# A new order of pieces and engine lists in a fused attention and expert kernel, with the inverse sums widened in four transfers

## Chip, cores and metric

The kernel runs on one core of one Trainium2 chip. The metric is device time in microseconds from launch to end; the time before is the median of three runs. Half a per cent of it is 3.5 us.

## What is computed

For each of 32 sequences of 256 tokens of width 128, in float32:

```python
x = x + attention(layernorm(x), Wq, Wk, Wv, Wo)
x = x + experts(layernorm(x), Wr, br, W1, b1, W2, b2)

def attention(h, Wq, Wk, Wv, Wo):   # 16 heads, q and k 16 wide, v 64 wide
    qf, kf = taylor_exp(q), taylor_exp(k)     # [1, x/d^(1/4), vec(x x^T)/sqrt(2d)]
    A = tril(qf @ kf^T)
    y = A @ v
    z = 1 / (qf . cumsum(kf) + EPS)           # that is, 1 / the row sums of A
    return (y * z) @ Wo

def experts(h, ...):                # the 2 best of 8, chosen by the first token of each sequence
    h = gelu(h @ W1[e] + b1[e]); o = h @ W2[e] + b2[e]; return sum(o over the two) / 2
```

The product of two Taylor features is a square: with t = q.k / sqrt(d), A = ((t + 1)^2 + 1) / 2. The kernel computes this square instead of the 273 features; the factor of a half cancels with z.

## The kernel before

The work is a software pipeline over sequences. In iteration b it has six parts at work, each on another sequence: the first norm (b + 2), q and k (b + 1), scores and v (b), the row sums (b - 1), the rest of attention (b - 2) and the experts (b - 3). Iterations -2 to 4 and 29 to 34 are written out, 5 to 28 run in a loop of two.

Every engine has a list of its own that gives its order in an iteration, written out by hand, and semaphores between them. TensorE (PE) goes through `SLOTS` (line 48):

- `s0` to `s3`: scores of two pairs of heads each (lines 846 and 849). 64 rows of the array are used by each head of a pair, 64 x 128; a tiled form.
- `y0` to `y3`: weighted values of two pairs (line 866), 64 columns for each head, 128 x 64; tiled. They share one PSUM tile, `ps_y`, so each waits for the `normalise` of the one before.
- `rowsum` (line 893): sums over keys with 32 columns, 128 x 32; tiled.
- `q`, `k` (916), `v0` to `v3` (927), `xT` (903), `x2T` (946), `wo` (938, the output projection), `up` (959), `down` (968): the whole array. `router` (952) is a matmul with one column.

All but s and y take turns in three PSUM banks; `take` waits until the third piece before in that order has been read. For `wo` that piece is `v2`, read by `copy_v(2)`; for `xT` it is `up`, read by the GELU; for `up` it is `k`, read by `low_part("k")`.

ScalarE (ACT) squares the scores (`square(p)`, line 489), makes the fp16 high parts of q, k and y (`high_part`, `high_y`, lines 503 and 496) and copies v out of PSUM (`copy_v`, line 511). VectorE (DVE) adds one to the squares (`add_one`, 656), adds keys for the row sums (`add_keys`, 662), subtracts the high parts (`low_part`, `low_y`, 668 and 701), multiplies y by z (`normalise(g)`, 694), norms, takes the reciprocal of the row sums (765 and 768), and chooses the experts (726 to 730). GpSimd (POOL) masks the squares, takes the inverse root of the variances and copies the chosen experts' weights.

The SP queue carries all transfers. Two detours go through memory: q and k are stored and loaded again as stacks (lines 344 and 359), and z, 32 numbers on each of 128 partitions, is stored (line 382) and loaded as `z_wide`, repeated over 64 partitions for each head of a pair, 1 MB (line 392). `normalise(g)` waits for both transfers of `z_wide`:

```python
reach(dve, z_widened, times(32, b, -1))
reach(dve, pv_done[g], b - 1)
dve.tensor_tensor(y_sb[:, 2 * g:2 * g + 2, :], ps_y[:, :, :], z_wide[:, 2 * g:2 * g + 2, :],
                  ALU.mult).then_inc(y_normed[g], 1)
```

Of the kernel before, what the change touches and what calls it, by code (L numbers as in the profile page):

```python
# [157 lines left out]
def block_kernel(nc, x, wq, wk, wv, wo, wr, br, w1, b1, w2, b2, out):  # L158
# [22 lines left out]
    with ExitStack() as ctx:  # L181
# [3 lines left out]
        def sem(name):  # L185
# [113 lines left out]
        sums_loaded, denom_done, z_done, z_out, z_widened = (  # L299
            sem(n) for n in ("sums_loaded", "denom_done", "z_done", "z_out", "z_widened"))  # L300
# [22 lines left out]
        def _(sp):  # L323
# [37 lines left out]
            def run(it):  # L361
                b, nxt = it.b, 1 - it.parity

                if SUM in it.parts:
                    reach_apart(sp, rowsum_copied, b + 0, w_loaded["q"])
                    for i in range(2):
                        sp.dma_start(sums[i * DV:(i + 1) * DV, :],
                                     rowsum[0::COPIES, i * L:(i + 1) * L].rearrange("g (c n) -> g c n", n=T * H)
                                     ).then_inc(sums_loaded, 16)
                if isinstance(b, int) and b == 0:  # L370
                    load_rest()
                if HEAD in it.parts:
                    store_parts(b, 0, "q")
                    store_parts(b, 1, "k")
                    reach_apart(sp, s_done[PAIRS - 1], b + 0, w_loaded["q"])
                    stack(b, 0, "q", nxt)
                if isinstance(b, int) and b == 1:
                    sp.dma_start(x_res[:, :, :], x_v[0]).then_inc(x_res_loaded, 16)
                if SUM in it.parts:
                    reach_apart(sp, z_done, b + 0, w_loaded["q"])  # L380
                    reach_apart(sp, z_widened, times(32, b, -1), w_loaded["q"])
# [15 lines left out]
                if EXP in it.parts:  # L397
                    reach_apart(sp, y_out_done, b - 2, w_loaded["q"])
                    sp.dma_start(out_v[batch(b) - 3], y_out[:, :, :]).then_inc(stored, 16)
# [74 lines left out]
        def _(act):  # L474
            def run(it):
# [40 lines left out]
                if it.attends:  # L516
                    square(0)
                if isinstance(b, int) and b == 2:
                    act.wait_ge(rest_loaded, 16 * 6)
                    b2_flat = b2_half[:, :, :].rearrange("p e d -> p (e d)")  # L520
                    nc.scalar.activation(b2_flat, b2_flat, ACT.Copy, scale=1.0 / TOP).then_inc(b2_halved, 1)
                if HEAD in it.parts:
                    high_part("q", 0)
# [14 lines left out]
                if it.attends:  # L538
                    square(2)
                if OUT in it.parts:  # L540
                    high_y(1)
                if VAL in it.parts:
                    copy_v(0)
                if it.attends:
                    square(3)
                    square(4)
                if EXP in it.parts:
# [6 lines left out]
                if VAL in it.parts:  # L554
                    copy_v(1)
                if OUT in it.parts:
                    high_y(2)
                if it.attends:
                    square(5)
                if VAL in it.parts:  # L560
                    copy_v(2)
                if OUT in it.parts:
                    high_y(3)
                if it.attends:
                    square(6)
                    square(7)
                if NORM in it.parts:
                    reach(act, unit_done["xT"], b + 3)
                    reach(act, unit_done["v3"], b + 1)
                    nc.scalar.activation(xT_hi[par][:, :], ps("xT")[:, 0:L], ACT.Copy).then_inc(xT_hi_done, 1)  # L570
                if VAL in it.parts:
                    copy_v(3)
# [4 lines left out]
        def _(dve):  # L577
# [67 lines left out]
            def run(it):  # L645
# [58 lines left out]
                if b == -2:  # L704
                    maxima(0)
                if EXP in it.parts:
                    reach(dve, unit_done["x2T"], b - 3)
                    norm(x1, mv2, rstd2, rstd2_done, xn2, xn2_done, b - 2)
                if b == -1:
                    maxima(1)  # L710
                if HEAD in it.parts:
                    low_part("q", 0)
                if isinstance(b, int) and b == 0:
                    maxima(2)
                if it.attends:
                    add_one(0)
                    add_one(1)
                if OUT in it.parts:
                    normalise(0)
                if b == -1:  # L720
                    scale_weights(1)
# [9 lines left out]
                if isinstance(b, int) and b == 0:  # L731
                    scale_weights(2)
                if it.attends:
                    add_keys(0)
                if OUT in it.parts:
                    low_y(0)
                    normalise(1)
# [6 lines left out]
                if b == -2:  # L744
                    scale_weights(0)
# [4 lines left out]
                if b == -1:  # L750
                    finish_scales(1)
                if OUT in it.parts:
                    normalise(2)
                if isinstance(b, int) and b == 0:
                    finish_scales(2)
                if it.attends:
                    add_one(3)
                if b == -1:
                    split_weights("v")
                if it.attends:  # L760
                    add_one(4)
                if SUM in it.parts:
# [11 lines left out]
                if isinstance(b, int) and b == 1:  # L774
                    split_weights("o")
                if OUT in it.parts:
                    low_y(2)
                    low_y(3)
                if b == -2:
                    finish_scales(0)  # L780
                if it.attends:
                    add_one(5)
# [4 lines left out]
                if b == -2:  # L787
                    split_weights("q")
                if it.attends:
                    add_one(6)  # L790
                    add_one(7)
# [9 lines left out]
                if it.attends:  # L801
                    add_keys(2)
                    add_keys(3)
                if b == -2:
                    split_weights("k")
# [219 lines left out]
```

## Time and profile before

| | us |
|---|---|
| median of three runs | 702.74 (700.33 to 703.0) |
| the profiled execution | 703.33 |
| its span, first to last instruction | 701.6 |
| busy: PE, DVE, ACT, POOL | 644.5, 592.0, 448.2, 342.0 |

The profile is of one execution. Times in it are microseconds from the start of the span; an "idle before" names what ended an engine's idle time. PE's matmuls are pipelined, so the distance from start to start tells what one costs, not its duration.

### The profile page before, as it was taken

How to read it: one execution, taken by the hardware profiler on the slowest of the kernel's cores; microseconds unless marked ns; L12 is line 12 of the kernel's file. 1: busy time of each engine (PE TensorE's matmuls, PEld its weight loads, DVE VectorE, ACT ScalarE, POOL GpSimd, SP SyncE). 2: the span in 40 equal slices, each digit the busy share in tenths (PEclk: the TensorE clock that was granted, in tenths of full speed). 3: DMA queues.
4: the chain of work that ended last, by engine and by line, in shares of the span. 5: the costliest groups of instructions: out<-in, count | busy, mean ns of one | idle time of the engine just before them, and what ended most of it. 6: DMA issues, size and time to landing. Idle time of an engine off the chain costs nothing. (4 is left out here: it accounts for less than half of the span.)

```text
span 701.6 us, 19833 instructions
## 1 busy us (share of the span) xinstructions
PE 644.5 (92%) x6473; PEld 406.3 (58%) x6473; DVE 592.0 (84%) x1481; ACT 448.2 (64%) x739; POOL 342.0 (49%) x588
## 2 busy tenths in 40 slices
PE   2576899999999999999999999999999999999874
PEld 1223556665666666665666666665666666665553
DVE  6577889989999999999888999999988899988742
ACT  1375577776667667776667667776667667776320
POOL 1143356555544555555644555555644555554311
PEclk9989999999999999999999999999999999999986
DMA  3735565555556655555556665555656665652330
GB/s 114 205 102 138 152 177 162 141 144 144 153 147 159 173 174 158 153 142 145 144 142 159 173 174 159 149 144 141 161 136 158 169 174 155 157 135 68 78 76 15
DMA packets 89391, 100.81 MB, mean 144 GB/s; under 512 B 16146, under 2 KB 76818, under 8 KB 85266
## 3 DMA queue, kind: packets, MB, share of 16 engines
q1 hardware_dynamic: 89362, 100.44, 53.8%
q8 instruction: 16, 0.26, 0.2%
q14 instruction: 13, 0.11, 0.0%
HBM read 78.39 MB, written 21.50 MB: 142 GB/s over the span
## 5 line engine op out<-in xcount | busy, mean ns | idle before, releaser
L432 POOL TENSOR_SCALAR_AFFINE_SELECT a_sb<-a_sb 128x512 f32<-128x512 f32 x256 | 203.6, 810 | 235.2 <-DVE a_sb L656 235.2
L489 ACT ACTIVATE a_sb<-ps_s,t_scale 128x768 f32<-128x768 f32 x256 | 228.0, 910 | 134.1 <-PE ps_s L849 134.1
L866 PE MATMUL ps_y<-a_sb,v_sb 128*64 128x256 f32 (+1 forms) x2048 | 197.5, 335 | 13.7 <-DVE y_sb L694 11.6
L866 PEld LDWEIGHTS ps_y<-a_sb,v_sb 128*64 128x64 f32 x2048 | 133.2, 138 | 77.8 <-issue 41.3
L656 DVE TENSOR_SCALAR a_sb<-a_sb 128x768 f32<-128x768 f32 x256 | 136.1, 560 | 6.3 <-ACT a_sb L489 6.1
L694 DVE TENSOR_TENSOR y_sb<-ps_y,z_wide 128x512 f32<-128x512 f32 x128 | 87.5, 683 | 21.7 <-PE ps_y L866 11.8
L701 DVE TENSOR_TENSOR y_lo<-y_sb,y_hi 128x512 f16<-128x512 f32 x128 | 88.1, 688 | 13.9 <-ACT y_hi L496 13.3
L496 ACT ACTIVATE y_hi<-y_sb 128x512 f16<-128x512 f32 x128 | 81.3, 635 | 26.1 <-DVE y_sb L694 26.1
L938 PE MATMUL ps_m<-wo_hi,y_hi 128*128 128x128 f16 x512 | 87.9, 219 | 2.1 <-DVE y_lo L701 1.9
L423 POOL TENSOR_TENSOR rstd<-var,minus_half 128x2 f32<-128x2 f32 x64 | 65.0, 1015 | 47.9 <-DVE var L680 47.9
L938 PE MATMUL ps_m<-wo_hi,y_lo 128*128 128x128 f16 x512 | 87.8, 219 | 0.0
L938 PE MATMUL ps_m<-wo_lo,y_hi 128*128 128x128 f16 x512 | 87.8, 219 | 0.0
L662 DVE TENSOR_TENSOR a_sb<-a_sb 128x512 f32<-128x512 f32 x128 | 85.2, 685 | 2.2 <-POOL a_sb L432 2.2
L511 ACT ACTIVATE v_sb<-ps_m 128x512 f32<-128x512 f32 x128 | 78.4, 612 | 1.1 <-PE ps_m L927 1.1
L846 PE MATMUL ps_s<-q_stack,k_stack 64*128 64x256 f16 x512 | 59.0, 279 | 8.2 <-DMA k_stack<-qk_parts 7.3
L893 PE MATMUL ps_m<-a_sb,pick_group 128*32 128x512 f32 x512 | 63.3, 612 | 3.5 <-DVE a_sb L662 3.5
L668 DVE TENSOR_TENSOR qk_parts_sb<-ps_m,qk_parts_sb 128x512 f16<-128x512 f32 x64 | 43.8, 684 | 14.1 <-ACT qk_parts_sb L503 14.1
L846 PEld LDWEIGHTS ps_s<-q_stack,k_stack 64*128 64x128 f16 x512 | 25.1, 94 | 48.0 <-issue 40.8
L938 PEld LDWEIGHTS ps_m<-wo_hi,y_hi 128*128 128x128 f16 x512 | 50.0, 98 | 4.0 <-DVE y_lo L701 3.3
L927 PE MATMUL ps_m<-w_hi,xT_hi 128*128 128x512 f16 x128 | 50.5, 395 | 0.2 <-ACT v_sb L511 0.2
L849 PE MATMUL ps_s<-q_stack,k_stack 64*128 64x128 f16 x512 | 50.7, 220 | 0.0
L445 POOL COPY w_sel<-w_sb 128x128 f32 x64 | 18.6, 291 | 65.5 <-issue 65.5
(90 smaller groups left out, 1002.9 us busy)
## 6 DMA issues: line engine op xcount, KB each, us to landing
z_wide<-inverse_sums SPq DMA_DIRECT2D x64, 512.0 KB, 6.8
qk_parts<-qk_parts_sb SPq DMA_DIRECT2D x64, 256.0 KB, 2.3
q_stack<-qk_parts SPq DMA_DIRECT2D x64, 256.0 KB, 3.0
k_stack<-qk_parts SPq DMA_DIRECT2D x64, 256.0 KB, 3.0
x_in<-in_L_attn_hidden_states SPq DMA_DIRECT2D x32, 128.0 KB, 3.6
x_res<-in_L_attn_hidden_states SPq DMA_DIRECT2D x32, 128.0 KB, 4.7
out<-y_out SPq DMA_DIRECT2D x32, 128.0 KB, 2.4
w_sb<-in_L_ffn_W SPq DMA_DIRECT2D x2, 512.0 KB
```

The source lines that it names most:

```text
L423: pool.tensor_tensor(rstd[:, :], var[:, :], minus_half[:, :], ALU.pow).then_inc(rstd_done, 1)
L432: pool.affine_select(out=blocks, in_=blocks, compare_op=ALU.is_ge, fill=0.0, base=0, pattern=[[0, 2], [0, 2], [1, P]], channel_multiplier= ...
L489: nc.scalar.activation(a_sb[par][:, p, :, P:P + HC], ps_s[p % 2][:, :, 0:HC], ACT.Square, bias=1.0, scale=t_scale[:, 0:1]).then_inc(square ...
L496: nc.scalar.activation(y_hi[:, 2 * g:2 * g + 2, :], y_sb[:, 2 * g:2 * g + 2, :], ACT.Copy).then_inc(y_hi_done[g], 1)
L511: nc.scalar.activation(v_sb[par][:, i % T, half * 512:(half + 1) * 512], ps(f"v{i}")[:, :], ACT.Copy).then_inc(v_ready[i], 1)
L656: dve.tensor_scalar(part, part, 1.0, None, ALU.add).then_inc(one_added[p], 1)
L662: last = dve.tensor_tensor(part[:, :, 0:P], part[:, :, P:2 * P], part[:, :, 2 * P:3 * P], ALU.add)
L694: dve.tensor_tensor(y_sb[:, 2 * g:2 * g + 2, :], ps_y[:, :, :], z_wide[:, 2 * g:2 * g + 2, :], ALU.mult).then_inc(y_normed[g], 1)
L701: dve.tensor_tensor(y_lo[:, 2 * g:2 * g + 2, :], y_sb[:, 2 * g:2 * g + 2, :], y_hi[:, 2 * g:2 * g + 2, :], ALU.subtract).then_inc(y_split[ ...
L846: pe.matmul(ps[:, i, P:HC], k_stack[par][rows[i], p, P:2 * P], q_stack[par][rows[i], p, :], start=True, stop=True)
L866: last = pe.matmul(ps_y[i * DV:(i + 1) * DV, p % 2, 0:cols[1] - cols[0]], v_sb[side][:, t, h * DV:(h + 1) * DV], a_sb[side][:, p, i, cols[ ...
L938: last = pe.matmul(ps[:, t * D:(t + 1) * D], y[:, p, c * P:(c + 1) * P], w[:, p, :], start=(p == 0 and n == 0), stop=(p == PAIRS - 1 and n ...
```

## The change

PE's list is laid anew. `v1` goes ahead of `y2`, `s3` ahead of `v3`, and `y0` behind `down` to the end of the iteration. Steps from a piece of the whole array to a tiled piece were eight in an iteration (q to rowsum, router to y1, v0 to y2, v1 to s2, up to y3, v3 to s3, wo to y0, down to the next s0) and are six (q to rowsum, router to y1, v1 to y2, up to y3, v2 to s3, down to y0). `y2` is now followed by `s2`, and `y0` by the next `s0`.

The lists of ACT and DVE follow. On SP, `z_wide` is loaded in four transfers: first pairs 0 to 3 for both heads, then pairs 4 to 7, with a semaphore for each half; `normalise(0)` and `normalise(1)` wait for the first half alone. The load of `x_in` moves ahead of the stores of q and k, the store of the output ahead of the load of `x_res`, and the six loads of the expert weights in iteration 0 behind the stacks.

```diff
-    ("s1", VAL), ("v0", VAL), ("y2", OUT), ("v1", VAL),
-    ("s2", VAL), ("up", EXP), ("y3", OUT), ("v2", VAL), ("v3", VAL),
-    ("s3", VAL), ("xT", NORM), ("wo", OUT), ("y0", SUM), ("down", EXP),
+    ("s1", VAL), ("v0", VAL), ("v1", VAL), ("y2", OUT),
+    ("s2", VAL), ("up", EXP), ("y3", OUT), ("v2", VAL),
+    ("s3", VAL), ("v3", VAL), ("xT", NORM), ("wo", OUT), ("down", EXP), ("y0", SUM),
...
+                def widen(h):
+                    reach_apart(sp, z_out, times(16, b, 0), w_loaded["q"])
+                    reach_apart(sp, y_normed[2 * h + 1], b - 1, w_loaded["q"])
+                    pairs = slice(h * PAIRS // 2, (h + 1) * PAIRS // 2)
+                    for i in range(2):
+                        sp.dma_start(z_wide[i * DV:(i + 1) * DV, pairs, :],
+                                     z_dram[i, pairs].unsqueeze(0).broadcast_to([DV, PAIRS // 2, L])
+                                     ).then_inc(z_widened[h], 16)
...
-                if isinstance(b, int) and b == 0:
-                    load_rest()
+                if HEAD in it.parts and (not isinstance(b, int) or b + 3 < B):
+                    reach_apart(sp, xn_done, b + 2, w_loaded["q"])
+                    sp.dma_start(x_in[nxt][:, :, :], x_v[batch(b) + 3]).then_inc(x_loaded[nxt], 16)
                 if HEAD in it.parts:
                     store_parts(b, 0, "q")
...
                 if HEAD in it.parts:
                     stack(b, 1, "k", nxt)
-                if HEAD in it.parts and (not isinstance(b, int) or b + 3 < B):
-                    reach_apart(sp, xn_done, b + 2, w_loaded["q"])
-                    sp.dma_start(x_in[nxt][:, :, :], x_v[batch(b) + 3]).then_inc(x_loaded[nxt], 16)
                 if SUM in it.parts:
-                    reach_apart(sp, z_out, times(16, b, 0), w_loaded["q"])
-                    reach_apart(sp, y_normed[PAIRS // 2 - 1], b - 1, w_loaded["q"])
-                    for i in range(2):
-                        sp.dma_start(z_wide[i * DV:(i + 1) * DV, :, :],
-                                     z_dram[i].unsqueeze(0).broadcast_to([DV, PAIRS, L])).then_inc(z_widened, 16)
+                    widen(0)
+                if isinstance(b, int) and b == 0:
+                    load_rest()
+                if SUM in it.parts:
+                    widen(1)
+                if EXP in it.parts:
+                    reach_apart(sp, y_out_done, b - 2, w_loaded["q"])
+                    sp.dma_start(out_v[batch(b) - 3], y_out[:, :, :]).then_inc(stored, 16)
...
-                    reach(dve, z_widened, times(32, b, -1))
+                    reach(dve, z_widened[g // 2], times(32, b, -1))
```

In the loop the two other lists are then (what moved is in the words of the code; iterations that are written out also move the steps that scale and split the weights):

```
ACT before: square(0) high q square(1) x2T high_y(0) rowsum high k square(2) high_y(1) copy_v(0)
            square(3) square(4) gelu copy_v(1) high_y(2) square(5) copy_v(2) high_y(3)
            square(6) square(7) xT_hi copy_v(3)
ACT after:  square(0) high q square(1) x2T high_y(0) rowsum high k square(2) copy_v(0) high_y(1)
            square(3) square(4) square(5) copy_v(1) high_y(2) gelu high_y(3) copy_v(2)
            square(6) xT_hi square(7) copy_v(3)
DVE before: norm x2, low q, add_one(0) add_one(1) normalise(0), router's choice, add_keys(0) low_y(0)
            normalise(1) ... (the rest as after)
DVE after:  norm x2, add_one(0), low q, normalise(0) add_one(1), router's choice, low_y(0) add_keys(0)
            normalise(1), moments of x_in, add_one(2), low k, low_y(1), normalise(2), add_one(3)
            add_one(4), reciprocal, normalise(3), norm x_in, low_y(2) low_y(3) add_one(5) add_keys(1)
            xT_lo add_one(6) add_one(7), x1 and its moments, add_keys(2) add_keys(3), y_out
```

## Rows read from the trace of the kernel before

**Rows 1.** The page, busy us, share of the span, instructions

```profile
PE 644.5 (92%) x6473; PEld 406.3 (58%) x6473; DVE 592.0 (84%) x1481; ACT 448.2 (64%) x739; POOL 342.0 (49%) x588
```

**Rows 2.** Windows view: stretch, its us, busy of PE, PEld, DVE, ACT, POOL, clock

```profile
121.53:633.98 512.45, 506.62 (x5251) 323.45 (x5252) 464.88 (x1164) 360.35 (x597) 276.68 (x468) 1.00 0.58 154
378.22:476.26 98.04, 97.45 (x1012) 62.26 (x1012) 89.60 (x226) 69.35 (x115) 53.18 (x91) 1.00 0.59 156
56.92:79.58 22.66, 18.56 (x188) 11.00 (x188) 15.88 (x35) 13.59 (x21) 7.88 (x11) 0.92 0.51 141
```

**Rows 3.** Timeline of PE, one iteration: start us, duration us, line

```profile
318.29 0.28 PE L846 MATMUL ps_s<-q_stack,k_stack 64*128 64x256 f16 x2
...
322.36 0.20 PE L952 MATMUL ps_m<-wr_sb,x2T 128*1 128x8 f32 x2
322.70 1.52 PE L866 MATMUL ps_y<-a_sb,v_sb 128*64 128x256 f32 x16
324.15 0.28 PE L846 MATMUL ps_s<-q_stack,k_stack 64*128 64x256 f16 x2
...
324.81 0.38 PE L927 MATMUL ps_m<-w_lo,xT_hi 128*128 128x512 f16 x1
325.03 0.38 PE L927 MATMUL ps_m<-w_hi,xT_lo 128*128 128x512 f16 x1
325.34 1.52 PE L866 MATMUL ps_y<-a_sb,v_sb 128*64 128x256 f32 x16
...
332.60 0.22 PE L938 MATMUL ps_m<-wo_hi,y_hi 128*128 128x128 f16 x1
...
335.38 1.52 PE L866 MATMUL ps_y<-a_sb,v_sb 128*64 128x256 f32 x16
336.83 1.16 PE L968 MATMUL ps_m<-w_sel,hT 128*128 128x128 f32 x8
337.92 0.28 PE L846 MATMUL ps_s<-q_stack,k_stack 64*128 64x256 f16 x2
```

**Rows 4.** Timeline of DVE, the same iteration

```profile
320.91 1.02 DVE L656 TENSOR_SCALAR a_sb<-a_sb 128x768 f32<-128x768 f32 x2
321.86 0.69 DVE L694 TENSOR_TENSOR y_sb<-ps_y,z_wide 128x512 f32<-128x512 f32 x1
322.59 0.15 DVE L726 TENSOR_TENSOR scores<-ps_m,br_sb 1x8 f32<-1x8 f32 x1
...
330.20 0.35 DVE L768 RECIPROCAL z<-denom 128x32 f32<-128x32 f32 x1
330.68 0.69 DVE L694 TENSOR_TENSOR y_sb<-ps_y,z_wide 128x512 f32<-128x512 f32 x1
```

**Rows 5.** Timeline of ACT, the same iteration: copy_v(2) and high_y(3)

```profile
331.66 0.61 ACT L511 ACTIVATE v_sb<-ps_m 128x512 f32<-128x512 f32 x1
332.14 0.65 ACT L496 ACTIVATE y_hi<-y_sb 128x512 f16<-128x512 f32 x1
```

**Rows 6.** Timeline of the SP queue, the same iteration: issues

```profile
331.19 1.16 SPq L359 DMA_DIRECT2D k_stack<-qk_parts  x2
332.61 0.40 SPq L387 DMA_DIRECT2D x_in<-in_L_attn_hidden_states  x1
333.26 1.13 SPq L392 DMA_DIRECT2D z_wide<-inverse_sums  x2
```

**Rows 7.** The tile z_wide, whole run: normalise's waits (us, times), landing

```profile
  DMA z_wide<-inverse_sums: 7.7, 9
...
DMA to landing us min/median/max: 4.6/6.8/8.7
```

**Rows 8.** Timeline of PE: y1 early, in the next iteration, and late

```profile
64.97 1.31 PE L866 MATMUL ps_y<-a_sb,v_sb 128*64 128x256 f32 x12 [3.42 <-DVE y_sb L694]
85.81 1.41 PE L866 MATMUL ps_y<-a_sb,v_sb 128*64 128x256 f32 x14 [1.31 <-DVE y_sb L694]
673.28 2.03 PE L866 MATMUL ps_y<-a_sb,v_sb 128*64 128x256 f32 x12 [0.72 <-DVE y_sb L694]
```

More of the change, by code:

```diff
@@ L298, in block_kernel @@
         keys_added, rowsum_copied = sem("keys_added"), sem("rowsum_copied")
-        sums_loaded, denom_done, z_done, z_out, z_widened = (
-            sem(n) for n in ("sums_loaded", "denom_done", "z_done", "z_out", "z_widened"))
+        sums_loaded, denom_done, z_done, z_out = (sem(n) for n in ("sums_loaded", "denom_done", "z_done", "z_out"))
+        z_widened = [sem(f"z_widened{h}") for h in range(2)]
         y_normed = [sem(f"y_normed{g}") for g in range(PAIRS // 2)]
@@ L369, in run @@
                                      ).then_inc(sums_loaded, 16)
-                if isinstance(b, int) and b == 0:
-                    load_rest()
+                if HEAD in it.parts and (not isinstance(b, int) or b + 3 < B):
+                    reach_apart(sp, xn_done, b + 2, w_loaded["q"])
+                    sp.dma_start(x_in[nxt][:, :, :], x_v[batch(b) + 3]).then_inc(x_loaded[nxt], 16)
                 if HEAD in it.parts:
                     store_parts(b, 0, "q")
+                if isinstance(b, int) and b == 1:
+                    sp.dma_start(x_res[:, :, :], x_v[0]).then_inc(x_res_loaded, 16)
+                if HEAD in it.parts:
                     store_parts(b, 1, "k")
@@ L376, in run @@
                     stack(b, 0, "q", nxt)
-                if isinstance(b, int) and b == 1:
-                    sp.dma_start(x_res[:, :, :], x_v[0]).then_inc(x_res_loaded, 16)
                 if SUM in it.parts:
                     reach_apart(sp, z_done, b + 0, w_loaded["q"])
-                    reach_apart(sp, z_widened, times(32, b, -1), w_loaded["q"])
+                    for h in range(2):
+                        reach_apart(sp, z_widened[h], times(32, b, -1), w_loaded["q"])
                     sp.dma_start(z_dram.rearrange("i g (c n) -> (i g c) n", n=T * H), z[:, :]).then_inc(z_out, 16)
@@ L396, in run @@
                     sp.dma_start(x_res[:, :, :], x_v[batch(b) - 1]).then_inc(x_res_loaded, 16)
-                if EXP in it.parts:
-                    reach_apart(sp, y_out_done, b - 2, w_loaded["q"])
-                    sp.dma_start(out_v[batch(b) - 3], y_out[:, :, :]).then_inc(stored, 16)
             iterations(sp, B, run)
@@ L521, in run @@
                     nc.scalar.activation(b2_flat, b2_flat, ACT.Copy, scale=1.0 / TOP).then_inc(b2_halved, 1)
+                if it.attends:
+                    square(0)
                 if HEAD in it.parts:
@@ L539, in run @@
                     square(2)
+                if VAL in it.parts:
+                    copy_v(0)
                 if OUT in it.parts:
                     high_y(1)
-                if VAL in it.parts:
-                    copy_v(0)
                 if it.attends:
@@ L546, in run @@
                     square(4)
+                    square(5)
+                if VAL in it.parts:
+                    copy_v(1)
+                if OUT in it.parts:
+                    high_y(2)
                 if EXP in it.parts:
@@ L553, in run @@
                     last.then_inc(gelu_done, 1)
-                if VAL in it.parts:
-                    copy_v(1)
                 if OUT in it.parts:
-                    high_y(2)
-                if it.attends:
-                    square(5)
+                    high_y(3)
                 if VAL in it.parts:
                     copy_v(2)
-                if OUT in it.parts:
-                    high_y(3)
                 if it.attends:
                     square(6)
-                    square(7)
                 if NORM in it.parts:
@@ L570, in run @@
                     nc.scalar.activation(xT_hi[par][:, :], ps("xT")[:, 0:L], ACT.Copy).then_inc(xT_hi_done, 1)
+                if it.attends:
+                    square(7)
                 if VAL in it.parts:
@@ L705, in run @@
                     maxima(0)
+                if b == -1:
+                    maxima(1)
+                if isinstance(b, int) and b == 0:
+                    maxima(2)
                 if EXP in it.parts:
@@ L708, in run @@
                     norm(x1, mv2, rstd2, rstd2_done, xn2, xn2_done, b - 2)
-                if b == -1:
-                    maxima(1)
+                if it.attends:
+                    add_one(0)
                 if HEAD in it.parts:
                     low_part("q", 0)
+                if b == -1:
+                    scale_weights(1)
                 if isinstance(b, int) and b == 0:
[L714 to L717, printed above, removed]
+                    scale_weights(2)
                 if OUT in it.parts:
                     normalise(0)
-                if b == -1:
-                    scale_weights(1)
+                if it.attends:
+                    add_one(1)
                 if EXP in it.parts:
@@ L730, in run @@
                     dve.max_index(best_at[:, :], best[:, :], scores[:, :]).then_inc(chosen, 1)
-                if isinstance(b, int) and b == 0:
-                    scale_weights(2)
+                if OUT in it.parts:
+                    low_y(0)
                 if it.attends:
@@ L735, in run @@
                 if OUT in it.parts:
-                    low_y(0)
                     normalise(1)
@@ L749, in run @@
                     low_y(1)
-                if b == -1:
-                    finish_scales(1)
-                if OUT in it.parts:
                     normalise(2)
-                if isinstance(b, int) and b == 0:
-                    finish_scales(2)
                 if it.attends:
@@ L758, in run @@
                 if b == -1:
-                    split_weights("v")
+                    finish_scales(1)
                 if it.attends:
                     add_one(4)
+                if isinstance(b, int) and b == 0:
+                    finish_scales(2)
+                if b == -2:
+                    scale_weights(0)
                 if SUM in it.parts:
@@ L773, in run @@
                     norm(x_in[par], mv1, rstd1, rstd1_done, xn, xn_done, b + 3)
-                if isinstance(b, int) and b == 1:
-                    split_weights("o")
                 if OUT in it.parts:
@@ L778, in run @@
                     low_y(3)
+                if it.attends:
+                    add_one(5)
                 if b == -2:
@@ L781, in run @@
                 if it.attends:
-                    add_one(5)
                     add_keys(1)
@@ L786, in run @@
                     dve.tensor_tensor(xT_lo[par][:, :], ps("xT")[:, 0:L], xT_hi[par][:, :], ALU.subtract).then_inc(xT_split, 1)
-                if b == -2:
-                    split_weights("q")
+                if b == -1:
+                    split_weights("v")
                 if it.attends:
                     add_one(6)
+                if isinstance(b, int) and b == 1:
+                    split_weights("o")
+                if it.attends:
                     add_one(7)
@@ L802, in run @@
                     add_keys(2)
+                if b == -2:
+                    split_weights("q")
+                    split_weights("k")
+                if it.attends:
                     add_keys(3)
-                if b == -2:
-                    split_weights("k")
                 if EXP in it.parts:
```

4 lines of the change are left out of this document (removed).

## Prediction

> **What bounds the kernel now.** I read the busy shares first. TensorE (PE) is busy for 92% of the span [rows 1]. In the middle of the run it is busy for 506.6 of 512.5 us, at the full clock [rows 2]. So the place to look at is PE's order of work there, piece by piece.
>
> Five undisturbed iterations take 98.04 us, 19.61 each. The 26 iterations between 121.53 and 633.98 take 512.45, which is 26 x 19.61 = 509.81 and 2.64 more [rows 2]. There are thus two questions: what makes the 19.61, and what makes the 2.64 and the stalls at the two ends of the run.
>
> The timeline of PE over one iteration answers the first [rows 3]. I count from the start of s0 (318.29). The router's matmul starts at 4.07, y1 at 4.41, the output projection wo at 14.31, y0 at 17.09, down at 18.54, the next s0 at 19.63. Pieces start back to back, with two small exceptions.
> The first is the edge between the forms. The next matmul of v0 follows after 0.22 us (324.81 to 325.03), but the first of y2 after 0.31 [rows 3]. A change of tiling costs 0.09. y1 to s1 takes 1.45, as y0 to down does [rows 3]: going from the 128x64 form to the 64x128 form costs as much as going to the whole array.
> The second is y1. Its PSUM tile is free only when normalise(0) has read it. That instruction starts at 3.57 and lasts 0.69 [rows 4], so it ends at 4.26, and y1 follows 0.15 later. y1 is thus set by VectorE (DVE) in every iteration, some 0.1 after PE would be ready.
>
> The second question is answered by the waits: DVE's normalise waited 7.7 us in 9 places for the transfer of z_wide [rows 7], and y1 stood still behind it for 3.42, 1.31 and 0.72 us at the ends of the run [rows 8]. The SP queue shows why. z_wide is issued at 14.97, behind the k stack and x_in [rows 6]; its second transfer, some 0.56 later, lands a median of 6.8 us after its issue [rows 7], at 22.3, which is 2.7 after the next s0. normalise(0) wants it at 3.57: 0.9 to spare. The slowest landing, 8.7, is 1.0 too late.
>
> **The forms.** The new list of pieces has six edges from the whole array to a tiled form in place of eight. Counted over all changes of form the saving is smaller. s1 to v0 to y2 to v1 to s2 had four changes; s1 to v0, v1 to y2 to s2 has three. s3 to xT, wo to y0 to down to s0 had four; with v3 behind s3 and down ahead of y0 it has s3 to v3, down to y0 to s0, which is three. So two changes go: 2 x 0.09 = 0.18 us an iteration. The rows price y to s as a full change, which is why it is two and not four.
> The Trainium skill, TensorEngine Tiling (Array Packing), Key Properties, says that it is the change of mode, not of tile, that drains TensorE. By that rule the new y2 to s2 and y0 to s0 cost a drain too, and the trace agrees with its 1.45 on both kinds of edge [rows 3]; by a count of whole-to-tiled edges alone it would be 4 x 0.09 = 0.36.
>
> **y1.** normalise(0) now stands ahead of add_one(1) and behind add_one(0) and the low part of q. A pair of add_ones fills 0.95 from its start to normalise(0) [rows 4], so one less brings it 0.47 forward, to 3.10; it ends at 3.79, and y1 could start at 3.94, before the router is out of the way. PE then sets y1. The trace has no free edge from router to y1. The lower bound is one change of form behind the router's start, 0.09; the upper is the present 0.34. I take 0.2, so y1 starts at 4.27 and wins 0.14. If nothing else binds, the iteration becomes 19.61 - 0.18 - 0.14 = 19.29.
>
> **What is late next.** The new order of ScalarE (ACT) puts high_y(3) ahead of copy_v(2), and wo takes the PSUM bank that copy_v(2) reads. high_y(3) waits for normalise(3). DVE reaches that by a run of work that hangs on the router (scores at 4.30 [rows 4], and the router's place does not move) and holds the same instructions in both lists. The reciprocal starts at 11.91 and lasts 0.35, to 12.26; normalise(3) starts at 12.39 now [rows 4], and y3 is earlier in the new list, so I take 12.26. It lasts 0.69, to 12.95. high_y(3) starts some 0.04 later, at 12.99; copy_v(2) follows 0.5 behind it, as the two followed each other before (0.48), and lasts 0.61 [rows 5]: it ends at 14.10. wo follows 0.15 behind its release, as y1 did: 14.25. Free of that, PE would be there at 14.31 - 0.14 - 0.09 (one change saved ahead of it) = 14.08. So 0.17 of the gain is given back here. From wo to the next s0 it is 5.32 now [rows 3], less one change 5.23. 14.25 + 5.23 = 19.48. Down's fp32 weights now load behind wo's 0.06 us matmuls; nothing in the trace shows that, between 0 and a tenth. I take **19.50** an iteration, 0.11 less than now. The ends are 19.29 (no wait for copy_v) and 19.61 (normalise(3) at 12.39 and the tenth).
> The other takes have room: DVE's busy time is 89.60 / 5 = 17.9 us an iteration [rows 2], below 19.5; moving add_one(0) ahead of the low part of q and low_y(0) ahead of add_keys(0) swaps instructions inside waits that DVE has there anyhow (it reaches the scores early). y_out and x_res change places on SP, and x_res is wanted an iteration later. I cost these at nothing; without the cover each is at most one DVE instruction, 0.5 to 0.7.
>
> **z_wide.** The four transfers carry the same bytes. The first pair follows the k stack directly, at 14.06 (331.19 and 1.16 [rows 6]) rather than 14.97, since x_in now goes ahead of the stores; that issue of 0.40 meets SP while it waits for the low part of k, and hides there. The landing of a half is not in the trace: the lower bound is half of 6.8, 3.4; the upper is 6.8. Issued by 14.6, it lands between 18.0 and 21.4, at most 1.8 after the next s0, and normalise(0) asks at 3.10. I take about 4.5, nearer to the bytes. Even the slowest landing of before (1.9 over the median) then fits. The second half is wanted by normalise(2) only after y2, several us later, so the two further issues cost nothing.
> The gains: 2.64 in the middle; 3.42 and 1.31 and 0.72 at the ends [rows 8], of which I count 3.3, 1.3 and 0.7. The iteration of 22.66 us at 56.92 has a mean clock of 0.92 [rows 2]: half clock for 2 x 0.08 x 22.66 = 3.6 us, 1.8 us of work lost at most. It comes in with the stall of 3.42; I take 1.0 of it back. Sum 2.6 + 3.3 + 1.0 + 1.3 + 0.7 = **8.9**.
>
> **The start.** The six weight loads now follow the stacks of batch 1, and the reductions and scale steps of the weights move within DVE's list. I cost this at nothing, with ends of 1.3 us either way, the size of the smaller stall there [rows 8].
>
> **Sum.** 27 regular iterations (the 26 and one at their side) x 0.11 = 3.0. 703.33 (the profiled execution, 0.6 above the median of 702.74) - 3.0 - 8.9 = 691.4, or 691.5.
>
> **Rivals.**
> B: copy_v(2) is in time and the new list runs free at 19.29: 27 x 0.32 = 8.6, so 685.8. For it: I may have one of three short ACT steps too long. Against it: the order on ACT is written down.
> C: the waits take all of the steady gain, 19.61: 694.4. For it: y3 also asks for normalise(2) with little room, and each such wait adds to wo's.
> E: the change in transfers does not do what it says: a half lands no sooner than a whole, and y1 stalls as before: 703.3 - 3.0 = 700.3. For it: the two transfers share the queue with the stacks. The Trainium skill, DMA: Bandwidth & Descriptors, Anatomy of one DMA, gives about 2.0 us for each transfer whatever its size (for those that GpSimd issues), plus bytes at 436 GB/s; by that estimate 512 KB takes 3.2 us and 256 KB 2.6, which speaks for E; the trace's 6.8 [rows 7] is far above both and speaks for a backlog of bytes.
> D, slower: wo stands behind normalise(3), high_y(3) and copy_v(2) without slack, so each us that normalise(3) ends late is a us in every iteration. For 706.8 the iteration must be 19.61 + (8.9 + 3.5) / 27 = 20.07, with normalise(3) 0.57 later than my 12.95; at 0.8 later it is 20.30 and 713. Against it: normalise(3) starts at 12.39 now without a delay.
>
> **Chances.** Forecast 0.52, B 0.18, C 0.13, E 0.08, D 0.09. Half a per cent (3.5 us) is about what a measurement of this kernel can tell from no change. Forecast, B and C are all faster by more: 0.83. E is within it: 0.09. D: 0.08. The range of 685 to 699 holds the first three.
>
> **What would show it.** The s0 to s0 distance of an undisturbed iteration (19.50; 19.29 for B, 19.61 for C); y1 some 0.2 behind the router with no wait for y_sb; a wait of wo's first weight load for copy_v(2); hardly any wait of DVE for z_wide, and 57 to 80 shorter by 4 us. I am wrong if normalise still waits for z_wide, or if wo starts later than 14.4 after s0.

## The result and the profile after

The changed kernel takes 675.64 us, the median of 4 runs (674.33 to 676.77). The kernel before takes 701.68 us on the same chip, the median of 4 (700.33 to 703.0). The ratio is 0.963 with a 95% interval of 0.960 to 0.966: 26 us faster, where 12 were forecast, and 9 below the lower end of the range (685). The profiled execution took 675.72 us, with a span of 674.0 against 701.6 before.

First the page of the kernel after: busy us, share of the span and instructions, answering to [rows 1], and the line of the z_wide transfers (count, KB each, median us to landing).

```profile
PE 630.4 (94%) x6473; PEld 402.7 (60%) x6473; DVE 588.2 (87%) x1481; ACT 448.0 (66%) x739; POOL 338.7 (50%) x588
...
z_wide<-inverse_sums SPq DMA_DIRECT2D x128, 256.0 KB, 5.1
```

PE has the same 6473 instructions and is busy for 14.1 us less; it sits idle for 13.5 us less. Next the windows of the kernel after: the same 26 iterations of the middle as in [rows 2], and the iteration that answers to the stretch at 56.92 there.

```profile
112.81:612.07 499.26, 499.25 (x5254) 322.85 (x5252) 461.26 (x1163) 359.88 (x597) 272.50 (x468) 1.00 0.55 159
53.94:72.95 19.01, 18.49 (x186) 10.90 (x187) 16.34 (x37) 13.07 (x20) 7.17 (x10) 0.91 0.55 162
```

In the middle PE is now busy for 499.25 of 499.26 us: the stalls are gone. But the stretch is 13.2 us shorter, and the stalls were only 2.6 of it. The early iteration went from 22.66 to 19.01, at a mean clock of 0.91 where it was 0.92.

So I cut both spans at the starts of s0, and put each part beside what the prediction gave to it:

| stretch | before, us | after, us | gain | forecast gain |
|---|---|---|---|---|
| up to the first s0 | 22.43 | 22.37 | 0.1 | 0 |
| iterations 0 and 1 | 34.48 | 31.57 | 2.9 | 0 |
| iterations 2 and 3 | 45.09 | 39.72 | 5.4 | 5.6 |
| the next 27 iterations | 531.97 | 518.41 | 13.6 | 5.6 (3.0 steady, 2.6 stalls) |
| from the last s0 to the end | 67.6 | 61.9 | 5.7 | 0.7 |

The undisturbed iteration went from 19.61 to 19.21: 27 x 0.40 = 10.8 of the 13.6, and the other 2.8 are stalls. Three rows are off: the start, the steady iteration and the end.

The timeline of PE over one undisturbed iteration of the kernel after (start, duration, line), answering to [rows 3]; s0 starts at 401.05:

```profile
401.05 0.28 PE L858 MATMUL ps_s<-q_stack,k_stack 64*128 64x256 f16 x2
...
405.12 0.20 PE L964 MATMUL ps_m<-wr_sb,x2T 128*1 128x8 f32 x2
405.25 1.52 PE L878 MATMUL ps_y<-a_sb,v_sb 128*64 128x256 f32 x16
...
410.42 1.13 PE L971 MATMUL ps_m<-x2T,w_sel 128*128 128x256 f32 x4
411.54 1.52 PE L878 MATMUL ps_y<-a_sb,v_sb 128*64 128x256 f32 x16
...
414.84 0.38 PE L915 MATMUL ps_m<-ident,xn 128*128 128x128 f32 x2
415.09 0.23 PE L950 MATMUL ps_m<-wo_hi,y_hi 128*128 128x128 f16 x1
...
417.78 1.11 PE L980 MATMUL ps_m<-w_sel,hT 128*128 128x128 f32 x8
418.82 1.52 PE L878 MATMUL ps_y<-a_sb,v_sb 128*64 128x256 f32 x16
420.27 0.28 PE L858 MATMUL ps_s<-q_stack,k_stack 64*128 64x256 f16 x2
```

y1 starts 0.13 behind the router (it was 0.34), wo at 14.04 (it was 14.31, forecast 14.25), and from wo to the next s0 it is 5.18 (it was 5.32). In the same iteration the timelines of DVE, ACT and the SP queue, answering to [rows 4], [rows 5] and [rows 6]:

```profile
403.67 0.68 DVE L703 TENSOR_TENSOR y_sb<-ps_y,z_wide 128x512 f32<-128x512 f32 x1
404.27 0.55 DVE L665 TENSOR_SCALAR a_sb<-a_sb 128x768 f32<-128x768 f32 x1
405.36 0.15 DVE L738 TENSOR_TENSOR scores<-ps_m,br_sb 1x8 f32<-1x8 f32 x1 [0.54 <-PE ps_m L964]
...
412.98 0.35 DVE L776 RECIPROCAL z<-denom 128x32 f32<-128x32 f32 x1
413.25 0.63 DVE L703 TENSOR_TENSOR y_sb<-ps_y,z_wide 128x512 f32<-128x512 f32 x1
```

```profile
413.92 0.63 ACT L505 ACTIVATE y_hi<-y_sb 128x512 f16<-128x512 f32 x1
414.45 0.58 ACT L520 ACTIVATE v_sb<-ps_m 128x512 f32<-128x512 f32 x1
```

```profile
414.04 1.15 SPq L359 DMA_DIRECT2D k_stack<-qk_parts  x2
415.43 2.42 SPq L369 DMA_DIRECT2D z_wide<-inverse_sums  x4
```

normalise(0) starts at 2.62 and ends at 3.30, 0.9 before y1. normalise(3) starts at 12.20, 0.08 before the reciprocal's end, and is done at 12.83; copy_v(2) is done at 13.98, and wo follows 0.06 later. The first z_wide transfer is issued at 14.38. Last, the tile z_wide over the whole run of the kernel after (us and times that normalise waited, and the landing), answering to [rows 7]:

```profile
  PE ps_y L878: 6.6, 12
...
DMA to landing us min/median/max: 3.5/5.1/7.0
```

normalise no longer waits for the transfer at all. Of the waits in [rows 8], no answer to the 3.42, the 1.31 or the 0.72 is left.

### The profile page after: what moved, and what is told of

The parts are those of the page before. It is cut to its first block and busy times, and to the rows that moved or that the text cites. A ratio compares the mean times of both kernels' runs of the same rounds, so it can differ in the third digit from the quotient of the medians.

```text
span 674.0 us, 19976 instructions
## 1 busy us (share of the span) xinstructions
PE 630.4 (94%) x6473; PEld 402.7 (60%) x6473; DVE 588.2 (87%) x1481; ACT 448.0 (66%) x739; POOL 338.7 (50%) x588
## 5 line engine op out<-in xcount | busy, mean ns | idle before, releaser
L441 POOL TENSOR_SCALAR_AFFINE_SELECT a_sb<-a_sb 128x512 f32<-128x512 f32 x256 | 198.8, 787 | 212.0 <-DVE a_sb L665 212.0
L878 PE MATMUL ps_y<-a_sb,v_sb 128*64 128x256 f32 (+1 forms) x2048 | 194.7, 332 | 2.5 <-DVE y_sb L703 2.4
L878 PEld LDWEIGHTS ps_y<-a_sb,v_sb 128*64 128x64 f32 x2048 | 130.8, 136 | 65.7 <-issue 27.0
L665 DVE TENSOR_SCALAR a_sb<-a_sb 128x768 f32<-128x768 f32 x256 | 141.8, 572 | 5.0 <-ACT a_sb L498 4.4
L703 DVE TENSOR_TENSOR y_sb<-ps_y,z_wide 128x512 f32<-128x512 f32 x128 | 85.8, 671 | 6.7 <-PE ps_y L878 6.6
L710 DVE TENSOR_TENSOR y_lo<-y_sb,y_hi 128x512 f16<-128x512 f32 x128 | 85.2, 683 | 3.2 <-ACT y_hi L505 2.8
L520 ACT ACTIVATE v_sb<-ps_m 128x512 f32<-128x512 f32 x128 | 76.2, 598 | 1.2 <-PE ps_m L939 0.8
L950 PEld LDWEIGHTS ps_m<-wo_lo,y_hi 128*128 128x128 f16 x512 | 50.1, 98 | 0.2
L950 PEld LDWEIGHTS ps_m<-wo_hi,y_lo 128*128 128x128 f16 x512 | 50.1, 98 | 0.0
```

Source lines behind the costliest of these rows:

```text
L441: pool.affine_select(out=blocks, in_=blocks, compare_op=ALU.is_ge, fill=0.0, base=0, pattern=[[0, 2], [0, 2], [1, P]], channel_multiplier= ...
L520: nc.scalar.activation(v_sb[par][:, i % T, half * 512:(half + 1) * 512], ps(f"v{i}")[:, :], ACT.Copy).then_inc(v_ready[i], 1)
L665: dve.tensor_scalar(part, part, 1.0, None, ALU.add).then_inc(one_added[p], 1)
L710: dve.tensor_tensor(y_lo[:, 2 * g:2 * g + 2, :], y_sb[:, 2 * g:2 * g + 2, :], y_hi[:, 2 * g:2 * g + 2, :], ALU.subtract).then_inc(y_split[ ...
L878: last = pe.matmul(ps_y[i * DV:(i + 1) * DV, p % 2, 0:cols[1] - cols[0]], v_sb[side][:, t, h * DV:(h + 1) * DV], a_sb[side][:, p, i, cols[ ...
L950: last = pe.matmul(ps[:, t * D:(t + 1) * D], y[:, p, c * P:(c + 1) * P], w[:, p, :], start=(p == 0 and n == 0), stop=(p == PAIRS - 1 and n ...
```

## The experiments

The theory: transfers in halves remove the stalls, the lists save two changes of form and DVE's hold on y1, and the wait that the prediction feared at wo is hardly there. Its rivals: copy_v(2) does hold wo by 0.17 and more is won elsewhere; the order of PE's pieces gives the gain by itself; the start gains from the place of the weight loads on the queue. What each says of a run stands in that run's expectation. For each kernel the profiled execution gives three numbers: the undisturbed iteration, the first four iterations, and the part from the last s0. They are 19.61, 79.6 and 67.6 for the kernel before, and 19.21, 71.3 and 61.9 for the kernel after. Each kernel was profiled once; the medians are of 4 to 13 executions.

**e1: only the four transfers**, in the kernel before.

```diff
-reach_apart(sp, y_normed[PAIRS // 2 - 1], b - 1, w_loaded["q"])
-for i in range(2):
-    sp.dma_start(z_wide[i * DV:(i + 1) * DV, :, :], ...).then_inc(z_widened, 16)
+for h in range(2):
     ...
+    reach_apart(sp, y_normed[2 * h + 1], b - 1, w_loaded["q"])
+    pairs = slice(h * PAIRS // 2, (h + 1) * PAIRS // 2)
+    for i in range(2):
+        sp.dma_start(z_wide[i * DV:(i + 1) * DV, pairs, :], ...).then_inc(z_widened[h], 16)
...
-reach(dve, z_widened, times(32, b, -1))
+reach(dve, z_widened[g // 2], times(32, b, -1))
```

> The kernel before with one part of the change: z_wide in four transfers with a semaphore for each half, at the place of the two; all lists as before. Theory 1 (the iteration of 19.61 is set by the changes of form on PE and by y1 behind normalise(0); the transfers only make the stalls): undisturbed iterations stay at 19.61, the 2.64 us of the middle and the waits of normalise for z_wide go, with them 4.3 of early stalls and 1 to 4 at the end: 688 to 694. Theory 2 (z_wide sets the pace of every iteration): undisturbed iterations fall to 19.2 to 19.4, 680 to 684. Theory 3 (halves land no sooner than wholes): stalls stay, 700 to 703.

Measured: 692.24 us against 699.58 on its chip, ratio 0.988 (0.985 to 0.991). The tile z_wide of e1:

```profile
  PE ps_y L870: 6.8, 13
...
DMA to landing us min/median/max: 3.5/5.0/6.5
```

The iteration stays at 19.61, and every wait for the transfer is gone. By the spans the first four iterations are 4.7 shorter (iterations 2 and 3 by 5.2, while 0 and 1 are 0.6 longer), the middle 2.9 and the end 4.0. The 4.0 is not the 0.72 of [rows 8] alone. Two windows of the end of the kernel before (columns as in [rows 2]):

```profile
667.00:673.70 6.70, 4.38 (x47) 3.29 (x46) 3.46 (x14) 0.91 (x2) 0.70 (x1) 1.00 0.83 180
673.70:680.50 6.80, 5.86 (x34) 4.03 (x30) 2.80 (x4) 0.73 (x2) 2.38 (x8) 0.50 0.00 0
```

In the second window the granted clock is 0.50, that is 1.2 GHz in place of 2.4. PE was busy for 5.86 us there, of which the full clock would save half, 2.9; with the stall it is 3.6. Ahead of it PE was busy for 4.38 of 6.70 us. e3, which keeps the stalls, keeps a drop of the same length (its last part takes 67.6). e1 has none: its granted clock is 1.00 from its last s0 up to its last 11.0 us, which run at 0.50 as the last 10.8 do in the kernel before. So the drop went when the stall went; that the stall brings it on is not shown, and e2 (the next run) speaks against the stall alone. There y1 of the same iteration waits 0.94 us, behind a normalise(0) that waits 1.33 us for z_wide, and the clock stays at 1.00:

```profile
654.21 1.52 PE L874 MATMUL ps_y<-a_sb,v_sb 128*64 128x256 f32 x16 [0.94 <-DVE y_sb L699]
```

```profile
653.60:660.40 6.80, 5.25 (x50) 3.88 (x52) 3.83 (x9) 2.62 (x5) 2.71 (x8) 1.00 0.01 2
```

Nor is a stretch in which PE is about as thinly busy always followed by a drop: in e1 it was busy for 4.45 of 7.00 us, and the clock stayed at 1.00 for the 5.00 us behind:

```profile
661.00:668.00 7.00, 4.45 (x46) 3.12 (x42) 4.12 (x16) 1.53 (x3) 1.80 (x7) 1.00 0.50 111
```

What brings the clock down there stays open.

**e2: the changed kernel with two whole transfers**, at the place of the first half.

```diff
-reach_apart(sp, y_normed[2 * h + 1], b - 1, w_loaded["q"])
+reach_apart(sp, y_normed[PAIRS // 2 - 1], b - 1, w_loaded["q"])
-    sp.dma_start(z_wide[i * DV:(i + 1) * DV, pairs, :], ...).then_inc(z_widened[h], 16)
+    sp.dma_start(z_wide[i * DV:(i + 1) * DV, :, :], ...).then_inc(z_widened[0], 16)
...
-widen(1)
```

> The changed kernel with z_wide in two whole transfers again, issued where its first half is now (x_in stays ahead of the stores). Theory 1: undisturbed iterations can still be 19.21, but normalise(0) asks at 2.6 after s0 and the whole lands at about 2.6, so waits of tenths in many iterations: 678 to 688, and the early stalls come back in part. Theory 2 (z_wide sets the pace): every iteration 19.5 or more, 690. Rival (the place in the queue is what matters, not the halves): as the changed kernel, 676.

Measured: 683.14 us, ratio to the kernel before 0.976 (0.972 to 0.979). The tile z_wide of e2:

```profile
  DMA z_wide<-inverse_sums: 18.0, 23
  PE ps_y L874: 5.3, 9
...
DMA to landing us min/median/max: 4.5/6.4/8.7
```

normalise waits for it 23 times, more often than before the change (9 times, [rows 7]), because it now asks for z_wide a us earlier (2.62 behind s0 in the kernel after, 3.57 before). So the halves are needed by the new DVE list and are not only a cure of old stalls.

**e3: only the new order of pieces**, in the kernel before.

```diff
-    ("s1", VAL), ("v0", VAL), ("y2", OUT), ("v1", VAL),
-    ("s2", VAL), ("up", EXP), ("y3", OUT), ("v2", VAL), ("v3", VAL),
-    ("s3", VAL), ("xT", NORM), ("wo", OUT), ("y0", SUM), ("down", EXP),
+    ("s1", VAL), ("v0", VAL), ("v1", VAL), ("y2", OUT),
+    ("s2", VAL), ("up", EXP), ("y3", OUT), ("v2", VAL),
+    ("s3", VAL), ("v3", VAL), ("xT", NORM), ("wo", OUT), ("down", EXP), ("y0", SUM),
```

> The kernel before with the new list of pieces on PE alone; lists of ACT, DVE and SP as before. Theory 1: two changes of form less, y1 still behind normalise(0): 19.42 where the old lists keep up, z_wide stalls as before: 693 to 699. Rival (the lists of ACT and DVE must follow): waits for copies and squares eat it, 19.6 or more, 700 to 720.

Measured: 702.20 us, ratio 1.004 (1.0015 to 1.0065): slightly slower. The iteration is 19.74. The timelines of PE and ACT of e3, around s3 of one iteration:

```profile
192.03 0.28 PE L846 MATMUL ps_s<-q_stack,k_stack 64*128 64x256 f16 x2
192.15 0.22 PE L849 MATMUL ps_s<-q_stack,k_stack 64*128 64x128 f16 x2
192.63 0.28 PE L846 MATMUL ps_s<-q_stack,k_stack 64*128 64x256 f16 x2 [0.25 <-ACT a_sb L489]
```

```profile
191.14 0.64 ACT L496 ACTIVATE y_hi<-y_sb 128x512 f16<-128x512 f32 x1
191.66 0.91 ACT L489 ACTIVATE a_sb<-ps_s,t_scale 128x768 f32<-128x768 f32 x1
```

s3 now comes earlier, and its second pair waits for a square that the old ACT list has behind a high_y. In the kernel after, the second pair starts 0.17 behind the first; here it is 0.60, so 0.43 is lost. Piece by piece, in the median of its iterations, e3 saves 0.11 from v0 to s2 and 0.14 from wo to the next s0, nearly as the kernel after does, and 0.06 from xT to wo, and loses 0.44 from v2 to xT: 0.13 in all. So the new order of PE is worth nothing without the new lists of ACT and DVE.

**e4: y0 ahead of down again**, in the changed kernel.

```diff
-    ("s3", VAL), ("v3", VAL), ("xT", NORM), ("wo", OUT), ("down", EXP), ("y0", SUM),
+    ("s3", VAL), ("v3", VAL), ("xT", NORM), ("wo", OUT), ("y0", SUM), ("down", EXP),
```

> The changed kernel with y0 ahead of down again: one change of form more in every iteration (wo to y0, y0 to down, down to s0 in place of down to y0, y0 to s0). Theory 1: 19.21 + 0.09 = 19.30, 678 to 679. Rival (changes between two tiled forms cost less than those to the whole array, so the count of six against eight is what matters): 19.4 or more, 681 or more. Rival (edges are hidden by other waits): 19.21, 676.

Measured: 680.41 us, ratio 0.972 (0.968 to 0.975); 19.35 an iteration, 0.14 more than after. PE of e4 around that place:

```profile
187.26 1.52 PE L878 MATMUL ps_y<-a_sb,v_sb 128*64 128x256 f32 x16
188.71 1.16 PE L980 MATMUL ps_m<-w_sel,hT 128*128 128x128 f32 x8
189.81 0.28 PE L858 MATMUL ps_s<-q_stack,k_stack 64*128 64x256 f16 x2
```

Here y0 to down is 1.45 and down to s0 1.10; after the change down to y0 is 1.04 and y0 to s0 1.45. The order of the two pieces is worth 0.14: about 0.09 as a change of form, and some 0.05 as a shorter down. The prediction had the sign of the second wrong: it feared up to a tenth for down's fp32 weight loads behind wo.

**e5: normalise(0) late again**, in the changed kernel's DVE list.

```diff
-    add_one(0)
...
-    normalise(0)
     (low part of q)
+    add_one(0)
     add_one(1)
+    normalise(0)
```

> The changed kernel with the former order at the head of DVE's list: low part of q, add_one(0), add_one(1), normalise(0). Theory 1 (y1 freed from normalise(0) gives 0.19 of the 0.40 us an iteration): normalise(0) starts at 3.55 again, y1 at 4.39, the iteration is 19.21 + 0.19 = 19.40, 27 x 0.19 = 5 more: 681. Rival (y1 is no bound; the earlier y1 is a by-product): 19.21, 676.

Measured: 680.65 us, ratio 0.971 (0.967 to 0.976); 19.34 an iteration, 0.13 more. DVE and PE of e5, s0 at 171.39:

```profile
174.95 0.68 DVE L703 TENSOR_TENSOR y_sb<-ps_y,z_wide 128x512 f32<-128x512 f32 x1
```

```profile
175.46 0.19 PE L963 MATMUL ps_m<-wr_sb,x2T 128*1 128x8 f32 x2
175.77 0.44 PE L877 MATMUL ps_y<-a_sb,v_sb 128*64 128x256 f32 x2
```

normalise(0) ends at 4.24, and y1 follows at 4.38 as in the kernel before. The order on DVE alone moves y1 by 0.18; 0.04 of it is lost again at y3, which in the changed kernel starts 1.10 behind up (it was 1.06) since normalise(2) is not quite done, and 0.01 at wo.

**e6: copy_v(2) ahead of high_y(3)**, the price of the wait that the prediction put at 0.17.

```diff
-    high_y(3)
     copy_v(2)
+    high_y(3)
```

> The changed kernel with copy_v(2) ahead of high_y(3) on ACT, as before the change. The step of the prediction that failed (wo waits 0.17 for copy_v(2)): if any wait is left, this frees it and the iteration falls by it, to 19.05 if it is 0.17. Theory 1 (the wait was priced too long; copy_v(2) ends 0.05 ahead of wo): 19.19 to 19.21, 675 to 676. Rival (low_y(3) then comes later and wo waits for it): over 19.25, 677 or more.

Measured: 675.45 us, beside 675.62 of e7 on the same chip; 19.18 an iteration, 0.03 less. ACT and PE of e6, s0 at 170.17:

```profile
182.97 0.60 ACT L520 ACTIVATE v_sb<-ps_m 128x512 f32<-128x512 f32 x1
183.46 0.62 ACT L505 ACTIVATE y_hi<-y_sb 128x512 f16<-128x512 f32 x1
```

```profile
183.96 0.38 PE L915 MATMUL ps_m<-ident,xn 128*128 128x128 f32 x2
184.18 0.22 PE L950 MATMUL ps_m<-wo_hi,y_hi 128*128 128x128 f16 x1
```

With copy_v(2) done at 13.40, wo starts 0.22 behind xT; in the kernel after 0.25. The wait was worth 0.03.

**e7 and e8: the start.** e7 puts the six weight loads back ahead of x_in and the stores on SP; e8 puts the maximum over Wo back behind the low part of q on DVE.

```diff
+load_rest()
 (x_in, stores, stacks, first half of z_wide)
-load_rest()
```

```diff
-    maxima(2)
     (low part of q)
+    maxima(2)
```

> The changed kernel with the six weight loads of iteration 0 ahead of the stores again. Theory A (the loads in front of the stores and stacks of batch 1 cost the start 3 us): the first two iterations are 16.3 and 18.1 as before the change, 678 to 679. Theory B (the start won by DVE's order, not by the queue): 15.0 and 16.6, 675 to 676.

> The changed kernel with the maximum over Wo of iteration 0 (one reduction of 1.2 us) behind the low part of q again. Theory B (it stood between the low part of q and the scale steps that the second scores wait for): the first iteration is 16.2 in place of 15.0, 676.5 to 677. Theory A (the queue): 15.0, 675 to 676.

Measured: e7 675.62 us (ratio 0.965, 0.960 to 0.970), which is the kernel after; e8 677.61 (0.968, 0.963 to 0.972). Iteration 0 takes 14.71 in e7, 17.10 in e8 and 15.02 in the kernel after. PE of the kernel before in iteration 0, then DVE and PE of the kernel after, then PE of e8 (L981 and L993 transpose the maximum over Wo, L985 and L997 spread its scale):

```profile
27.29 0.37 PE L981 MATMUL ps_y<-ident,w_absmax 128*2 128x128 f32 x1 [1.35 <-DVE w_absmax L584]
29.23 0.58 PE L985 MATMUL ps_y<-w_diag,ones 2*128 2x2 f32 x2 [1.57 <-DVE w_diag L597]
```

```profile
20.45 1.21 DVE L593 TENSOR_REDUCE w_absmax<-wo_sb 128x1 f32<-128x1024 f32 x1
```

```profile
25.66 0.42 PE L993 MATMUL ps_y<-ident,w_absmax 128*2 128x128 f32 x1
27.06 0.58 PE L997 MATMUL ps_y<-w_diag,ones 2*128 2x2 f32 x2 [0.97 <-DVE w_diag L606]
```

```profile
27.10 0.37 PE L993 MATMUL ps_y<-ident,w_absmax 128*2 128x128 f32 x1 [1.35 <-DVE w_absmax L593]
28.45 0.58 PE L997 MATMUL ps_y<-w_diag,ones 2*128 2x2 f32 x2 [0.97 <-DVE w_diag L606]
```

The maximum now runs at 20.45, while PE waits for the first stack, and the stall of 1.35 before its transpose is gone; the second stall is 0.6 shorter. Together that brings s1 of iteration 0 from 7.32 behind s0 to 5.20. e8 brings back the 1.35 (s1 at 6.71), and with it 2.1 us in iteration 0, 1.5 over the first four (72.8 for 71.3) and 2.0 in the median. The 1.5 is the least sure of these: the first four iterations take 70.2 to 72.5 among the other kernels with the changed lists, as their half-clock stretches differ. In e8 iteration 0 is also 0.8 longer than in the kernel before (16.35), so without this step the rest of the change would not have made it shorter. So this part of the start's gain comes from where one reduction stands on DVE, and none from the queue.

**e9, e10 and e12: is there more?** e9 is e6 with normalise(2) ahead of low_y(1), so that y3 doesn't wait. e10 is e9 with a router of 64 columns in place of one. e12 is the changed kernel once more, on the same chip.

```diff
-    low_y(1)
     normalise(2)
+    low_y(1)
```

```diff
-pe.matmul(ps[0:1, L:L + E], x2T[:, 0:1], wr_sb[:, :], start=True, stop=True)
+pe.matmul(ps[0:64, L:L + E], x2T[:, 0:64], wr_sb[:, :], start=True, stop=True)
```

> The changed kernel with copy_v(2) ahead of high_y(3) and, on DVE, normalise(2) ahead of low_y(1). Theory 1: y3 waits 0.05 for normalise(2) and wo 0.03 for copy_v(2) in every iteration; without both it is 19.13, 27 x 0.08 = 2 less: 673 to 674. Rival (low_y(1) and what follows come later and something else waits): 19.18 or more, 675 or more.

> As the run with normalise(2) first, and the router's matmul loads 64 columns of x2T in place of one (63 rows of its result are not read), so that it has y1's 128x64 form and router to y1 is no change of form. Theory 1 (a change costs 0.09 wherever it stands): y1 at 4.11 to 4.15 in place of 4.20, 19.05 to 19.09, 671 to 672. Rival (the edge is set by the router's own run and by the load of y1's weights, or the wider load costs what the change gave): 19.13 or more, 673 to 675.

> The changed kernel once more, unaltered, so that the two others are compared with it on one chip: 19.21 an iteration, 675 to 676, by every theory.

Measured: e9 674.01 us (ratio 0.962, 0.959 to 0.964), e10 674.00 (0.961, 0.958 to 0.964), e12 676.02 (0.964, 0.961 to 0.966). The iteration is 19.13, 19.11 and 19.21. By the iterations e9 should win 27 x 0.08 = 2.2 us, and the medians differ by 2.0, but the intervals overlap. e9 is the best version that I have. e10 adds 0.02 an iteration: the edge from the router to y1 is not a matter of equal form, and what sets it stays open.

## Why the prediction was right and wrong

**Right: the waits for z_wide; wrong: the clock that I took back with them.** Halves landed in 5.1 where I took 4.5, and the waits vanished (e1, and e2 without halves keeps them). That halves land no sooner (E) is excluded. The middle gave 2.8 for the forecast 2.6. Iterations 2 and 3 gave 5.4 for 5.6, but of other terms: in e1, with the transfers alone, they gave 5.2, and the stalls were 4.7 of it. I had added 1.0 for the clock, and the clock did not come back (0.91 in iteration 2, 0.92 before). What made up for it was not taken apart, so that this row comes out near its forecast is in part luck. The Trainium skill, DMA: Bandwidth & Descriptors, Anatomy of one DMA, adds about 2.0 us of fixed cost to bytes at 436 GB/s, for transfers that GpSimd issues; by that estimate a half would save 0.6. The trace of these SP transfers differs: the median fell by 1.7, from 6.8 to 5.1.

**Right: two changes of form.** From v0 to s2 PE wins 0.10, and from wo to s0 another 0.09 (e3, e4). y to s0 kept its 1.45.

**Wrong: the step "What is late next", and with it the steady iteration.** I chained normalise(3), high_y(3) and copy_v(2) up to wo and gave back 0.17. Two links were too long. normalise(3) starts 0.06 earlier (0.08 before the reciprocal has ended, where I put it at the end, though [rows 4] show normalise(0) starting 0.07 before the add_ones end) and lasts 0.63 for 0.69; that is 0.12, and it is still 0.12 at the end of copy_v(2), which follows high_y(3) by 0.53 for 0.50 and lasts 0.58 for 0.61. And wo follows its release by 0.06, where I took y1's 0.15. Together 0.21: wo at 14.04 for 14.25. Without the wait PE is there at 14.01 (e6) where I had 14.08, so 0.03 of the wait is left. y1 won 0.19 for 0.14, since it follows the router by 0.13 and not 0.2, and down became 0.05 shorter. normalise(0) came at 2.62 and not at 3.10, as add_one(0) does not delay the low part of q, which starts at 2.01 in both kernels; y1 does not depend on that, as PE sets it now. The account of the iteration:

| stretch of the iteration | forecast | measured |
|---|---|---|
| y1 | -0.14 | -0.19 |
| v0 to s2, one change of form | -0.09 | -0.10 |
| up to y3, normalise(2) late | 0 | +0.04 |
| v2 to wo, copy_v(2) late | +0.17 | -0.01 |
| wo to next s0 | -0.09 | -0.14 |
| sum | -0.15 | -0.40 |

The forecast's sum is from the 19.63 of the iteration shown, so 19.48; I had rounded it up to 19.50, 0.11 below 19.61, for down's weights. Rival B, copy_v(2) in time, was the mechanism; its 19.29 lacked the last 0.08, and 27 iterations make 2.2 us of that. Its 685.8 is 10.1 above the profiled execution all the same: the 2.2, and the start and the end below.

**Wrong: the start at nothing.** I gave it 1.3 either way by the size of a later stall, and did not price the reduction over Wo, whose stall of 1.35 stood in the trace of before. It was 2.9, of which e8 shows about 2 for that reduction. The second iteration became 1.6 shorter by itself (18.14 to 16.55): its rowsum waited 1.21 us for add_keys in the kernel before and does not now, and takes 2.4 us where it took 3.6. Three windows of second iterations, of the kernels before and after and of e10, show that this is two things:

```profile
38.78:56.92 18.14, 12.91 (x91) 5.30 (x92) 14.24 (x30) 10.56 (x17) 7.86 (x11) 0.81 0.35 105
```

```profile
37.38:53.94 16.56, 11.82 (x90) 5.19 (x91) 13.31 (x27) 11.50 (x17) 7.97 (x10) 0.90 0.77 225
```

```profile
37.18:54.84 17.66, 13.16 (x91) 5.36 (x92) 12.85 (x27) 11.61 (x17) 7.56 (x10) 0.81 0.69 207
```

With the changed lists and a mean clock of 0.81 to 0.84 (e4, e6, e8, e9, e10) it takes 17.2 to 17.7, so 0.5 to 1.0 goes with the lists; at 0.90 or 0.91 (after, e2, e5, e7, e12) it takes 15.8 to 16.7, so the rest goes with a shorter stretch at half the clock. What sets that stretch stays open.

**Mis-sized: the last stall at 0.7.** It was 5.7. Four us came with the transfers alone (e1): the stall, and the 6.8 us at half the clock behind it, whatever brings that on. For the 3.42 I had counted a clock loss, for the 0.72 none; the clock of that window was not read. The other 1.7 came with the rest of the change and were not taken apart.

Rival C is excluded by 19.21, and D by wo's start at 14.04. The sum of the three errors is 7.8 + 2.9 + 5.0 = 15.7, which is the difference of 27.6 and 11.9.

## What to carry to other kernels

When a new order removes a wait of the bound engine, work out the chain to the next release link by link, each from the middle of its rows; a wait of less than the sum of their errors is as likely not there, and it is multiplied by every iteration. Behind a stall of 0.72 us the clock stood at half for 6.8 us here, behind one of 0.94 in e2 it did not fall: look up the granted clock behind each stall, and do not take a clock loss as won back with it. And a transfer that is in time for one list can be late for the next. So an order of one engine is tried together with the lists and transfers around it: PE's order alone gave nothing (e3), the transfers alone 7.3 us (e1), and all but the halves about 16 (e2).

## What was not expected of the hardware

- Four transfers of 256 KB, issued one behind the other, land in a median of 5.1 us, where two of 512 KB land in 6.8 (before) or 6.4 (e2, the new lists), though they carry the same bytes.
- The time from a release to the waiting matmul was 0.06 us for wo behind copy_v(2) and 0.14 for y1 behind normalise(0) (e5). It is not one number.
- DVE's next instruction starts 0.08 before the one ahead of it has ended (normalise(3) behind the reciprocal, add_one(1) behind normalise(0)).
- down's fp32 matmuls took 0.05 less behind wo than behind a tiled piece (1.04 against 1.09 to 1.10).
